# FFN operand rows of a gated attention block: transposed by the DMA crossbar from f16 halves in SBUF, where TensorE transposed them in f32

### Which function is being tuned?

```python
def fp4_quant_dequant(x):                 # blocks of 16 along the last dim
    xb = x.reshape(shape[:-1] + (shape[-1] // 16, 16))
    scale = jnp.maximum(jnp.max(jnp.abs(xb), axis=-1, keepdims=True) / 6.0, 1e-12)
    idx = jnp.searchsorted(_MID, jnp.abs(xb / scale))
    return (_GRID[idx] * jnp.sign(xb / scale) * scale).reshape(shape)

def fp4_linear(x, w):
    return jnp.einsum('bsk,nk->bsn', fp4_quant_dequant(x), fp4_quant_dequant(w))

def _L0_ffn_ref(x, w_gate, w_up, w_down):  # 512 -> 1408 -> 512
    h = jax.nn.silu(fp4_linear(x, w_gate)) * fp4_linear(x, w_up)
    return fp4_linear(h, w_down)

x = x + jnp.tanh(g_xattn[0]) * _L0_xattn_ref(_layernorm(x), ctx_512, ctx_512, ...)
x = x + jnp.tanh(g_ffn[0]) * _L0_ffn_ref(_layernorm(x), w_gate, w_up, w_down)
```

### Which lines change?

The high and low halves are now made before the transpose, in SBUF with rows on the partitions: ScalarE copies f32 to f16, GpSimd subtracts. One crossbar DMA per 512 columns then carries both halves across, straight into the layout that the products read; all of them are issued from SyncE, whose program is unrolled over the 32 tiles. TensorE has no FFN transposes any more. The PSUM banks that this leaves let the down product use two. ScalarE now centres the row, and the factor 1/sigma goes into the block scales, so that VectorE's pass over the row for it goes. The buffer of x across is double.

```diff
+    def centred(self, act, j, p, i):
+        act.wait_ge(self.s["l2"], self.count(j, p, 1, 1))
+        if i >= 1:
+            act.wait_ge(self.s["xl_ok"], self.count(*self.prev(j, p), 1, 1))
+        self.nc.scalar.activation(self.xq, self.y[p], ACT.Identity, bias=self.lt[:, 4:5], scale=1.0
+                                  ).then_inc(self.s["xn_ok"], 1)
+
+    def scales(self, dve, j, p):
-        d.tensor_scalar(self.xq, self.y[p], lt[:, 4:5], lt[:, 6:7], ALU.subtract, ALU.mult).then_inc(s["xn_ok"], 1)
         dve.wait_ge(s["xn_ok"], count(j, p, 1, 1))
         d.tensor_reduce(self.xam[:], self.blocks(), AX.X, ALU.max, apply_absolute_value=True).then_inc(s["xred"], 1)
+        dve.wait_ge(s["rstd_ok"], count(j, p, 1, 1))
         dve.wait_ge(s["xred"], count(j, p, 1, 1))
-        d.tensor_scalar(xs[:], self.xam[:], 1.0 / 6.0, self.TINY, ALU.mult, ALU.max).then_inc(s["xs_ok"], 1)
+        d.tensor_scalar(xs[:], self.xam[:], lt[:, 6:7], self.TINY, ALU.mult, ALU.max).then_inc(s["xs_ok"], 1)
...
-    def transposed(self, pe, j, p, i, where):
-        pe.wait_ge(s["xo_ok"], count(j, p, 1, 1))
-        for kt in range(self.D // P):
-            m = self.nc.tensor.transpose(self.bank[where][:, kt * P:(kt + 1) * P], self.xq[:, kt * P:(kt + 1) * P],
-                                         self.ident[:])
-        m.then_inc(s["xt_ps"], 1)
-    def low(self, dve, j, p, where):
-        dve.wait_ge(self.s["xt_hi"], self.count(j, p, 1, 1))
-        self.nc.vector.tensor_tensor(self.low_t, self.bank[where][:].rearrange("p (k n) -> p k n", n=self.P),
-                                     self.high_t, ALU.subtract).then_inc(self.s["xt_lo"], 1)
+    def high(self, act, j, p, i):
+        act.wait_ge(self.s["xo_ok"], self.count(j, p, 1, 1))
+        self.nc.scalar.copy(self.xhl[:, 0, :], self.xq).then_inc(self.s["xh_ok"], 1)
+    def low(self, pool, j, p, i):
+        pool.wait_ge(self.s["xh_ok"], self.count(j, p, 1, 1))
+        self.nc.gpsimd.tensor_tensor(self.xhl[:, 1, :], self.xq, self.xhl[:, 0, :], ALU.subtract
+                                     ).then_inc(self.s["xl_ok"], 1)
+    def transposed(self, sp, j, p, i):
+        sp.wait_ge(self.s["xh_ok"], self.count(j, p, 1, 1))
+        sp.wait_ge(self.s["xl_ok"], self.count(j, p, 1, 1))
+        sp.dma_start_transpose(self.xt[p], self.xhl[:].rearrange("p a d -> p (a d)")).then_inc(self.xt_dma[p], 16)
...
+            def h_transposed(j, p, i):                      # SyncE
+                if i >= 1:
+                    sp.wait_ge(s["dn_ps"], count(*prev(j, p), 1, 1))
+                for c in range(NC):
+                    a = 2 * 512 * c
+                    sp.wait_ge(s["hh_ok"], count(j, p, NC, c + 1))
+                    sp.wait_ge(s["hl_ok"], count(j, p, NC, c + 1))
+                    sp.dma_start_transpose(ht[:, 8 * c:8 * c + 2 * WIDE[c] // P, :], hhl[:, a:a + 2 * WIDE[c]]
+                                           ).then_inc(ht_dma[c], 16)
+            def body(j, p, i):
...
+                if i >= 1:
+                    h_transposed(*prev(j, p), i - 1)
                 if i >= 2:
                     store(*prev(*prev(j, p)))
+                if i < last:
+                    tiles.transposed(sp, *nxt(j, p), i + 1)
...
+            def h_parts(j, p, i, ahead=None):               # GpSimd
+                h_back(j, p, 0)
+                h_back(j, p, 1)
+                h_low(j, p, i, 0)
+                h_back(j, p, 2)
+                if ahead is not None:
+                    tiles.rstd(pool, *ahead)
+                h_low(j, p, i, 1)
+                h_low(j, p, i, 2)
             def body(j, p, i):
+                if i >= 1:
+                    h_parts(*prev(j, p), i - 1, nxt(j, p) if i < last else None)
                 if i < last:
-                    tiles.rstd(pool, *nxt(j, p))
                     tiles.scaled(pool, *nxt(j, p))
                     tiles.back(pool, *nxt(j, p))
-                h_back(j, p)
+                    tiles.low(pool, *nxt(j, p), i + 1)
...
             def body(j, p, i):                              # TensorE
                 for c in range(NC):
                     gate_up(j, p, i, c)
-                    if i >= 1:
-                        h_transposed(*prev(j, p), i - 1, c)
                 if i >= 1:
-                    down(*prev(j, p), i - 1, 0, 4)
-                if i < last:
-                    tiles.transposed(pe, *nxt(j, p), i + 1, 6)
-                if i >= 1:
-                    down(*prev(j, p), i - 1, 4, FT)
+                    down(*prev(j, p), i - 1)
...
             def body(j, p, i):                              # ScalarE
+                if i < last:
+                    tiles.centred(act, *nxt(j, p), i + 1)
+                if i >= 1:
+                    for c in range(NC):
                         h_high(*prev(j, p), i - 1, c)
...
             def body(j, p, i):                              # VectorE
                 if i < last:
                     tiles.stats(dve, *nxt(j, p))
-                    tiles.normalise(dve, *nxt(j, p), i + 1)
+                if i >= 2:
+                    result(*prev(*prev(j, p)))
+                if i < last:
+                    tiles.scales(dve, *nxt(j, p))
                 hidden(j, p, i, 0)
-                if i >= 1:
-                    h_low(*prev(j, p), 0)
...
```

More of the change, by code:

```diff
@@ L89, in gated_block @@
         qf = sb("qf", [P, 2, CH], f32)
-        tiles = TokenTiles(nc, sem, sb, xc, qf, half, bank, ident, x1_rows)
+        tiles = TokenTiles(nc, sem, sb, xc, qf, half, x1_rows)
         ph = ExitStack()
@@ L359, in _ @@
                 load_units(Round(NCH // 2 - 1, 1, last, 2))
+                tiles.transposed(sp, 0, 0, 0)
                 store_units(Round(NCH // 2 - 1, 1, last, 2))
@@ L450, in quantised @@
                         tiles.back(pool, 0, 0)
+                        tiles.low(pool, 0, 0, 0)
                     if chunk is not None:
@@ L722, in _ @@
                 out_product(NCH // 2 - 1, 1, last, 0, 1)
-                tiles.transposed(pe, 0, 0, 0, 5)
                 out_product(NCH // 2 - 1, 1, last, 1, 2)
@@ L854, in body @@
                                 unit_magnitude(rnd, k)
+                        if i == last and n == 5:
+                            tiles.centred(act, 0, 0, 0)
                         if i >= 1 and n % 4 == 3 and n >= 7 and n // 4 - 1 < rnd.size:
@@ L871, in _ @@
                     unit_magnitude(rnd, n)
-                tiles.high(act, 0, 0, 5)
+                tiles.high(act, 0, 0, 0)
                 for n in range(rnd.size):
@@ L1055, in body @@
                         if hg == 0 and i == last:
-                            tiles.normalise(dve, 0, 0, 0)
+                            tiles.scales(dve, 0, 0)
                         if i == 0 and hg == 1:
@@ L1141, in _ @@
                 x_out(NCH // 2 - 1, 1, 0)
-                tiles.low(dve, 0, 0, 5)
                 x_out(NCH // 2 - 1, 1, 1)
@@ L1147, in _ @@
                 x_out(NCH // 2 - 1, 1, 3)
-        ffn(nc, sb, bank, ident, ffn_gate_t, gate_up, w_top, w_pow, dn_rows, x1_rows, out_rows, tiles,
+        ffn(nc, sb, bank, ffn_gate_t, gate_up, w_top, w_pow, dn_rows, x1_rows, out_rows, tiles,
             [(s["x1_out"], 16 * TC * NCH), (s["w_st"], 16 * 2 * KT * len(WIDE))])
@@ L1161, with __init__ @@
     GRID, GRID_MIN = 2.0 ** 22, 1.5 * 2.0 ** 22
[L1163 removed]
+    def __init__(self, nc, sem, sb, xc, qf, half, x1_rows):
         f32, f16 = mybir.dt.float32, mybir.dt.float16
[L1165 removed]
+        self.nc, self.x1_rows, self.half = nc, x1_rows, half
         self.D = xc.shape[2]
@@ L1173, in __init__ @@
         self.yr_in = [sem(f"yr_in{p}") for p in range(2)]
+        self.xt_dma = [sem(f"xt_dma{p}") for p in range(2)]
+        self.ht_dma = [sem(f"ht_dma{c}") for c in range(self.NC)]
         self.y = [xc[:, p, :] for p in range(2)]
         self.xq, self.xm = xc[:, 2, :], xc[:, 3, :]
-        hl = qf[:, 0, :].bitcast(f16)
-        self.high_t, self.low_t = [hl[:, h * self.D:(h + 1) * self.D].rearrange("p (k n) -> p k n", n=self.P)
-                                   for h in range(2)]
+        self.xhl = sb("xhl", [self.P, 2, self.D], f16)
+        self.xt = [qf[:, p, :].bitcast(f16).rearrange("p (k n) -> p k n", n=self.P) for p in range(2)]
         self.st = sb("f_st", [self.P, 6], f32)
@@ L1238, in normalise @@
         dve.wait_ge(s["xr_ok"], count(j, p, 1, 1))
-        d.tensor_scalar(xs[:], xs[:], -1.0, None, ALU.mult)
-        d.tensor_scalar(xrc[:], xrc[:], self.BELOW, None, ALU.mult).then_inc(s["xrc_ok"], 1)
+        d.tensor_scalar(xrc[:], xrc[:], lt[:, 6:7], 6 * self.BELOW, ALU.mult, ALU.mult)
+        d.tensor_scalar(xs[:], xs[:], -1.0, None, ALU.mult).then_inc(s["xrc_ok"], 1)
     def scaled(self, pool, j, p):
@@ L1288, in ffn @@
-def ffn(nc, sb, bank, ident, ffn_gate_t, gate_up_w, w_top, w_pow, dn_rows, x1_rows, out_rows, tiles,
+    def high(self, act, j, p, i):
+        act.wait_ge(self.s["xo_ok"], self.count(j, p, 1, 1))
```

(158 more changed lines are left out.)

28 lines of the change are left out of this document (9 added, 19 removed).

### What does the profiler show before the change?

One profiled execution on the slowest core, in us unless ns is written; L12 is line 12 of the kernel. 1 busy time (PEld: TensorE's weight loads), 2 busy tenths in 40 slices (PEclk: granted clock), 3 DMA queues, 4 the chain that ended last, 5 costly groups with the idle time before them and its releaser, 6 DMA issues.

```text
span 1229.3 us, 18349 instructions
## 1 busy us (share of the span) xinstructions
PE 1124.0 (91%) x6145; PEld 559.3 (46%) x6145; DVE 1051.4 (86%) x2192; ACT 412.3 (34%) x706; POOL 415.9 (34%) x401
## 2 busy tenths in 40 slices
PE   5377999999998568999999999999999999999998
PEld 3142443443453224455555555555555555555554
DVE  5787988988987777988988988988988988988976
ACT  1324565555554252223223222222222222222222
POOL 4313645645642652322322222222232232132131
PEclk8787999999999789999999999999999999999999
DMA  5743434434416235010010010010010010010010
GB/s 208 248 152 98 126 125 138 131 113 141 130 64 187 57 107 186 18 43 26 29 48 26 26 51 26 26 51 26 26 51 26 26 51 26 26 44 33 17 35 18
DMA packets 65924, 91.71 MB, mean 75 GB/s; under 512 B 16984, under 2 KB 32096, under 8 KB 65632
## 3 DMA queue, kind: packets, MB, share of 16 engines
q1 hardware_dynamic: 65024, 90.20, 22.9%
q10 hardware_dynamic: 864, 1.05, 0.2%
HBM read 57.68 MB, written 19.66 MB: 63 GB/s over the span
## 4 chain that ended last, share of the span: by engine, by line
PE 59%; DVE 2%; ACT 0%; POOL 0%; issue 0%; POOLq 0%; ACTq 0%; DVEq 0%
PE bank L1426 36%; PE bank L1456 18%; PE bank L1443 3%; PE bank L1273 2%; DVE h L1568 0%; DVE ham L1552 0%; DVE h L1549 0%; DVE h L1578 0%; DVE h L1575 0%; POOL h L1395 0%; DVE hrc L1564 0%; ACT sg L1488 0%; ACT L1488 0%; DVE htl L1599 0%; DVE hrc L1566 0%
## 5 line engine op out<-in xcount | busy, mean ns | idle before, releaser
L1426 PE MATMUL bank<-gate_up,qf 128*128 128x512 f16 (+1 forms) x2304 | 473.4, 362 | 6.4 <-DVE qf L1284 2.4
L1426 PEld LDWEIGHTS bank<-gate_up,qf 128*128 128x128 f16 x2304 | 225.6, 98 | 228.3 <-issue 4.0
L1395 POOL TENSOR_TENSOR h<-h,hsn 128x512 f32<-128x512 f32 (+1 forms) x96 | 107.3, 1141 | 333.1 <-DVE hsn L1594 332.6
L1456 PE MATMUL bank<-down_w,hth 128*128 128x512 f16 x704 | 209.4, 379 | 0.0
L1488 ACT ACTIVATE sg<-bank,cgu 128x512 f32<-128x512 f32 (+1 forms) x96 | 62.6, 652 | 410.0 <-PE bank L1426 410.0
L1456 PE MATMUL bank<-down_w,htl 128*128 128x512 f16 x352 | 133.4, 379 | 0.0
L1456 PEld LDWEIGHTS bank<-down_w,hth 128*128 128x128 f16 x704 | 68.8, 98 | 69.2
L618 PE MATMUL bank<-woh,ohl 128*128 128x512 f16 x256 | 81.9, 385 | 11.5 <-DVE xr L938 8.3
L1549 DVE TENSOR_TENSOR h<-sg,bank 128x512 f32<-128x512 f32 (+1 forms) x96 | 61.5, 640 | 32.0 <-ACT sg L1488 30.6
L1578 DVE SCALAR_TENSOR_TENSOR h<-hm,h 128x512 f32<-128x512 f32 (+1 forms) x96 | 85.8, 893 | 3.3
L928 DVE TENSOR_REDUCE nm<-bank 128x4 f32<-128x512 f32 x128 | 80.6, 678 | 1.9 <-PE bank L581 1.9
(11 more groups left out here) (178 smaller groups left out, 1810.4 us busy)
## 6 DMA issues: line engine op xcount, KB each, us to landing
xc<-in_x_dram SPq DMA_DIRECT2D x8, 1024.0 KB, 5.6
qs<-qh SPq DMA_DIRECT2D x64, 128.0 KB
xr<-in_x_dram SPq DMA_DIRECT2D x8, 1024.0 KB, 5.1
x_after_attention<-xr SPq DMA_DIRECT2D x32, 256.0 KB, 2.5
xc<-x_after_attention SPq DMA_DIRECT2D x32, 256.0 KB, 3.0
yr<-x_after_attention SPq DMA_DIRECT2D x32, 256.0 KB, 2.6
out_dram<-yr SPq DMA_DIRECT2D x32, 256.0 KB, 2.0
qs<-ql SPq DMA_DIRECT2D x32, 128.0 KB
```

The costliest lines, as they stand in the source:

```text
L1395: g.tensor_tensor(blocks(hb[p][:, a:b]), blocks(hb[p][:, a:b]), per_block(hsn[:, a // BLK:b // BLK], WIDE[c] // BLK), ALU.mult).then_inc(s ...
L1426: m = mm(bank[2 * c + half][:, 0:WIDE[c]], a[:, kt, :], w[:, kt, col:col + WIDE[c]], start=n == 0, stop=n == 3 * KT - 1)
L1456: m = mm(bank[7][:], a[:, ft, :], w[:, ft, :], start=ft == 0 and n == 0, stop=ft == FT - 1 and n == 2)
```

### How long did it take before?

| | |
|---|---|
| time, median of 3 | 1232.61 us (1231.26 to 1232.92) |
| span of the profiled execution | 1229.3 us |
| PE busy | 1124.0 us, 91% |
| VectorE (DVE) busy | 1051.4 us, 86% |
| ScalarE (ACT) busy | 412.3 us, 34% |
| GpSimd (POOL) busy | 415.9 us, 34% |
| DMA traffic | 91.71 MB, mean 75 GB/s |

### What happened to the run time?

Slower: a run takes 4.6% more time than it did.

The changed kernel takes 1288.58 us (1287.15 to 1290.09), the kernel before 1232.76 us (1231.26 to 1233.13): a ratio of 1.0455 (95% interval 1.044 to 1.047), 55.8 us slower.

What follows compares the result with a forecast made beforehand. TensorE was taken as the FFN bound, with VectorE as long after the change; 21.6 us per tile, 1.6 less, over 31 tiles: 1232.6 - 50 + 6 for DMA trips at the ends, about 1189 us, range 1160 to 1265.

Steps and rivals of the forecast that it cites:

- TensorE is the bound and its transposes are all on the path: FFN part: TensorE busy 399.69 of 400 us; removing f32 transposes takes 2.4 us off each tile, to about 20.9 us.
- VectorE comes to about 21.3 us per tile: FFN tile: VectorE's 20.5 us of work falls to some 17.4, then GpSimd contention and 1/sigma waiting bring about 21.3.
- contention: FFN tile: VectorE ops beside the busier GpSimd run longer, losing perhaps 2 us per tile.
- a longer wait for 1/sigma: FFN tile: 1/sigma stands behind a subtraction and a scaling of h; VectorE waits another 1 to 2 us.
- A crossbar trip of 256 KB takes 2 to 3 us: FFN tile's DMA transposes: assumed 2 to 3 us per 256 KB, though no crossbar transpose rate was available.
- 6 us for the trips at the start and the end: Kernel's two ends: DMA trips that nothing hides there give back about 6 us.
- The strongest way to the other side: FFN loop: four queued crossbar trips, 6 us per 256 KB, make tiles about 25 us, kernel about 1290; slower 0.28.

### Why the change made the kernel slower, and where the prediction failed

**The main cause.** The change took the transposes off TensorE as meant, but put four subtractions on GpSimd and reordered ScalarE, GpSimd and VectorE so that another loop became the bound: VectorE, which had 2.7 us of unfilled time per tile, with its waits on ScalarE and GpSimd. It takes 24.97 us per tile against 23.24 us before. Its busy time did not fall (20.5 us per tile before, 20.56 us after), though it had lost some 3 us of ops: the second roundings of the two 512-column chunks of h rose from 0.69 to 1.43 us each, and two block scale ops from 181 to 1127 ns and from 173 to 448 ns, all beside GpSimd, 2.7 us together. (Some 0.1 us of this is the new form of the block scale ops, which took 242 and 241 ns when the subtractions were cut to 16 columns.) Its unfilled time rose to 4.4 us: 2.15 us for 1/sigma, queued on GpSimd behind a low half and a scaling of h, 1.2 us for silu, queued on ScalarE behind a magnitude of another chunk, and about 1 us in small gaps. That this is the cause is shown: with four places in the instruction order changed (1/sigma ahead of a low half on GpSimd, the row scale behind a rounding on VectorE, and on ScalarE silu of the first chunk ahead of a high half and silu of the third ahead of a magnitude), no work taken out and the same crossbar trips, the kernel took 1179.47 us instead of 1288.58 us, and a tile 21.39 us. Moving 1/sigma ahead of the low half alone gave 1.23 us per tile; moving the row scale behind a rounding alone, which took GpSimd from beside it, gave 0.60 us; cutting the four subtractions to 16 columns alone gave 2.05 us.

**TensorE is the bound and its transposes are all on the path: right, the size too large.** The forecast took the 2.4 us per tile of busy time in the transpose groups as what would go. Where TensorE was full again without them (four orders changed), the tile took 21.39 us against 23.24 us, 1.85 us less. The busy time of these short matmuls counts a tail that the next matmul overlaps: in the timeline of the kernel before, four transposes of h issued at 501.04 us are listed with 0.60 us, but the next product starts at 501.48 us, 0.44 us later.

**VectorE comes to about 21.3 us per tile: the step that failed.** It was summed as 20.5 us of busy time, less 3.1, plus 2 for contention, plus 1 to 2 for a longer wait for 1/sigma. The measured loop is 3.7 us longer: 1.2 us of that is busy time (20.56 us against 19.4), 2.5 us unfilled time (4.4 us against 1.9). Contention was named but undersized: busy time came back by 3.2 us where 2 were allowed, 2.7 us of it in the four ops above; the rest is not traced to an op. And busy time was taken for length, the larger fault: in the kernel before VectorE was also unfilled for 2.7 us per tile (0.74 us for 1/sigma, 1.07 us for silu, the rest small gaps), which a sum of busy times leaves out. The wait for 1/sigma grew by 1.4 us, as forecast. The 1.2 us wait for silu behind the magnitude of another chunk was not foreseen at all.

**A crossbar trip of 256 KB takes 2 to 3 us: right for x, just above for h.** They took 2.8 us (x) and 3.1 us (h, median over trips of 256 and 192 KB issued three in a row), and lay off the path: with each x transposed twice in sequence, gate/up started 2.7 us later in the tile and the kernel took 1291.05 us, with 24.97 us per tile as without it; and the 1179.47 us with four orders changed were reached with all trips kept.

**6 us for the trips at the start and the end: too large.** Of the 55.8 us, 31 tiles of 1.73 us explain 53.6, which leaves about 2 us for both ends; with four orders changed about 4 us are left. No run took these ends apart.

**The strongest way to the other side.** It named about 1290 us, close to the time measured, but by slow crossbar trips of 6 us in a loop with the products. The trips were not slow and not in the loop; that its number fits is chance. The forecast range ended at 1265 us and did not hold the 1288.58 us.

**Contention with GpSimd.** A rounding of 512 columns with both inputs in SBUF took 0.69 us alone and 1.43 us when it started inside a GpSimd op; one of 384 columns beside GpSimd took 1.30 us. The VectorE op that multiplies silu by a product in PSUM was not held up: with four orders changed it started at 910.35 us, inside two subtractions (910.26 to 912.31 us), and took 0.69 us. The Trainium skill, "SBUF — State Buffer", section "SBUF: two separate sides", says that VectorE ops in a mode with two ports, or with two SBUF inputs against a GpSimd op that reads SBUF, and GpSimd ops take one shared port pair as an exclusive lock: whichever starts first has it for the whole instruction, and the other blocks fully. The traces agree: the 512-column rounding that started at 913.56 us, inside a GpSimd op that ended at 914.44 us, ended at 914.99 us; the 1.13 us block scale op ran from 906.52 to 907.65 us, inside the two subtractions that began at 906.46 us, and took 0.24 us when they were 16 columns wide.

**Crossbar trips beside VectorE.** VectorE's 128x512 scaling of h took 0.69 us in the changed kernel at 917.22 us, with the trip of x under way (DMA share 0.47 from 917.20 to 917.95 us) and GpSimd idle, and 0.69 us in the kernel before at 906.76 us, with a share of 0.00. The Trainium skill, "SBUF — State Buffer", section "SBUF: two separate sides", says that engine ports and DMA ports are disjoint and that a DMA cannot be slowed by a compute op, nor the reverse. The traces agree as far as these two ops go.

**The clock.** After TensorE had idled 3.59 us for x, its granted clock fell: it was 0.50 to 0.51, the lower of its two levels (1.2 GHz of 2.4), from 895.4 to 898.4 us, and 1.00 again in the rest of that tile. In the next tile, after 1.58 us of idle time, it stayed at 1.00. The gate/up products of the slower tile took 16.12 us, and 14.4 us with four orders changed. That made TensorE look busier, but it cost no time, since the products still ended before silu read them.

### What carries over to other kernels?

Before work is moved off a full engine (here TensorE), walk the loop of the next engine op by op, with its gaps, and not its busy sum: VectorE at 88% had waits and gaps in its loop that a sum of busy times left out. Work given to GpSimd can be paid twice, once there and once in the VectorE ops beside it that it holds up (0.69 to 1.43 us for a rounding here), and in an in-order queue each new op delays whatever stands behind it: place the ops that the bound engine waits for (here 1/sigma and silu) ahead of those that have slack. A quick sign of which side binds is the idle time before the reader of the products: ScalarE idled 229.8 us of 400 in front of silu while TensorE was the bound, 0 when it was not.

### What did the runs show of the hardware that was not expected?

A crossbar transpose of 128x1024 f16 (256 KB) from SBUF to SBUF took 2.8 us from issue to landing, no longer than the plain 256 KB load of x beside it (2.9 us), and the four trips of a tile (960 KB) took the mean DMA share of the FFN stretch only from 0.11 to 0.30. A 128x32 VectorE op with one tensor input and a scalar from SBUF took 1.127 us beside GpSimd subtractions of 512 and 384 columns and 0.242 us when these were cut to 16 columns, so small ops are held up as well as wide ones.
